# Turning y by 32x32 blocks on VectorE and a trip through device memory, in place of four TensorE transposes

## The chip, the cores and the metric

The kernel runs on one core of one Trainium2 chip. The metric is the device time of one execution, in microseconds (us), as the median of three runs. Five engines work from their own instruction streams and meet at semaphores: TensorE (PE, matmuls and transposes; its weight loads are listed apart as PEld), VectorE (DVE), ScalarE (ACT), GpSimd (POOL) and SyncE (SP, which here only issues transfers). SBUF is the on-chip memory with 128 partitions; PSUM, eight banks of 128x512 f32, is where TensorE writes.

## The reference

A transformer layer on x of shape 32 x 256 x 128 in float32: attention with eight heads, residual and layernorm, then a feed-forward part with ternary weights, residual and layernorm.

```python
x = _layernorm(x + attention(x, Wq, Wk, Wv))        # eight heads, softmax over 256 keys
h = silu(tlin(x, w1_w, w1_s)) * tlin(x, w2_w, w2_s) # 128 -> 512
h = gelu(tlin(h, h1_w, h1_s))                       # 512 -> 512
h = gelu(tlin(h, h2_w, h2_s))                       # 512 -> 512
x = _layernorm(x + tlin(h, w3_w, w3_s))             # 512 -> 128, called y below
```

`tlin(x, w, s)` is `einsum('bsi,oi->bso', x, w) * s`.

## The kernel before, in words

Two batch entries make a pair: 512 tokens. There are 16 pairs. The feed-forward part works on features in partitions and 512 tokens in columns. Its last layer (`layer4`) leaves y of a pair as 128 features x 512 tokens in a PSUM bank. The residual and the second layernorm need tokens in partitions, so y must be turned: four 128x128 blocks, one for each 128 tokens.

The order of work is written out by hand for each engine. `cycle(k)` for k = 1 to 14 interleaves, on TensorE, the attention of pair k, the feed-forward of pair k-1, the late layers of pair k-2 and the turn of y of pair k-3. The other engines have a loop over k with their own lists. `last` is the stretch for pair 15, whose feed-forward is done in two halves; it also turns y of pairs 12, 13 and 14. So 15 pairs have their y turned (12 in the cycles, 3 in the last stretch); pair 15 gets its y with tokens in partitions straight from a matmul.

The path of y of pair f before the change:

- ScalarE `yt_copy(f)` (in cycle f+2) scales the bank of `layer4` into `yt` in SBUF.
- TensorE `turn_y(f)` (in cycle f+3) makes four transposes of `yt` into the bank YT_BANK (bank 3 in the cycles).
- VectorE `y_add(f)` adds the residual x1 in that bank, `stats2_of(f)` takes mean and variance from it, GpSimd `rstd2_of(f)` makes the factor, VectorE `norm2(f)` writes the normalised rows to `y` in SBUF.
- SyncE `store(f)` sends `y` to the output. It also issues the loads `load_res` and `load_xt`, in the order of its loop.

Since bank 3 is used again by `turn_prob(k, 2)`, that step waits for `norm2(k - 3)` (semaphore y_ready). Matmul operands are split into a high part (`_hi`, fp32r) and a remainder (`_lo`, by `minus`), which gives ScalarE and VectorE most of their work: for each bank of results a `_high` copy on ScalarE and a `_low` subtraction on VectorE.

Of the kernel before, what the change touches and what calls it, by code (L numbers as in the profile page):

```python
# [12 lines left out]
P = 128  # L13
# [20 lines left out]
YT_BANK = (3,)  # L34
# [5 lines left out]
def need(eng, sem, value):  # L40

    if value > 0:
        eng.wait_ge(sem, value)
# [20 lines left out]
YT_OTHER = {(12, 0): 6, (13, 0): 5, (14, 0): 0}  # L64
# [10 lines left out]
def layer_kernel(nc, x, x_t, wq_t, wk_t, wv_t, w1_t, w2_t, h1_t, h2_t, w3_t, scales_t, row_t, out):  # L75
# [21 lines left out]
    with ExitStack() as ctx:  # L97
        def sb(name, shape, dt=F32, at=None):
            return (at or ctx).enter_context(nc.sbuf_tensor(name, shape, dt))

        def sem(name):
            return ctx.enter_context(nc.semaphore(name))
# [3 lines left out]

        ident = sb("ident", [P, P])
# [76 lines left out]
        s_l4, s_yt, s_yt_mm, s_yadd = sem("l4_mm"), sem("yt_ready"), sem("yt_mm"), sem("y_added")  # L184
# [51 lines left out]
        def at_bank(table, other, i, n):  # L236
            return bank[other.get((i, n), table[n])]
# [16 lines left out]
        def x1_of(i):  # L254
            return x1[i % 2]

        def tiles_in(psum):
            return psum.rearrange("p (t d) -> p t d", d=D)
# [4 lines left out]
        def sum2_of(f):  # L263
            return tiles_in(at_bank(YT_BANK, YT_OTHER, f, 0)[:, :])

# [18 lines left out]
        def _(sp):  # L284
            def load_xt(i):
                if there(i) and i > 0:
                    sp.wait_ge(s_xt_lo, i)
                    sp.dma_start(xt_in[:, :], x_t[i]).then_inc(s_xin, 16)

            def load_res(i):  # L290
                if there(i) and i > 0:
                    sp.wait_ge(s_radd, 2 * i)
                    sp.dma_start(res[:, :, :], x_rows[i]).then_inc(s_res, 16)

            def store(i):
                if there(i):
                    sp.wait_ge(s_y, i + 1)
                    sp.dma_start(out_rows[i], y[:, :, :]).then_inc(s_yfree, 16)

            def store_half(b):  # L300
                sp.wait_ge(s_y, LAST + b + 1)
                t = slice(b * NT, (b + 1) * NT)
                sp.dma_start(out_rows[LAST][:, t, :], res[:, t, :]).then_inc(s_yfree, 16)
# [17 lines left out]
            for k in range(1, LAST):  # L321
                store(k - 3)
                load_res(k)
                load_xt(k + 2)
            load_res(15)
            store(12)
            store(13)
            store(14)
# [204 lines left out]
        def _(act):  # L533
# [87 lines left out]
            def yt_copy(f):  # L621
                if there(f):
                    act.wait_ge(s_l4, after(f, 2, 2))
                    need(act, s_yt_mm, f)
                    nc.scalar.activation(yt[:, :], at_bank(L4_BANK, L4_OTHER, f, 0)[:, :], ACT.Copy,
                                         scale=scales[:, 4 * KC:4 * KC + 1]).then_inc(s_yt, 1)
# [304 lines left out]
        def _(dve):  # L931
# [88 lines left out]
            def norm(dst, src, tiles, mv, rstd):  # L1020
                for t in tiles:
                    last = nc.vector.tensor_scalar(dst[:, t, :], src[:, t - tiles[0], :], mv[:, t, 0:1], rstd[:, t:t + 1],  # L1022
                                                   ALU.subtract, ALU.mult)
                return last
# [8 lines left out]
            def stats2_of(f):  # L1033
                if there(f):
                    stats(f, sum2_of(f), range(TT), stats2, mv2, s_yadd, f + 1, s_st2, s_mv2)
# [27 lines left out]

            def y_add(f):
                if there(f):
                    dve.wait_ge(s_yt_mm, f + 1)
                    turned = sum2_of(f)
                    nc.vector.tensor_tensor(turned, turned, x1_of(f)[:, :, :], ALU.add).then_inc(s_yadd, 1)

            def norm2(f):  # L1070
                if there(f):
                    need(dve, s_yfree, 16 * f)
                    hold(dve, s_rs2, f + 1)
                    norm(y, sum2_of(f), range(TT), mv2, rstd2).then_inc(s_y, 1)
# [157 lines left out]
            for k in range(1, LAST):  # L1232
# [45 lines left out]
                pt_low(k, 6)  # L1278
                t_low(k + 1, 1)
# [82 lines left out]
            silu(14, 2)  # L1362
            gate(14, 2)
# [36 lines left out]
            norm1(15, 1)  # L1400
            low_half(1, 0, 1)
# [47 lines left out]
        def _(pe):  # L1449
# [156 lines left out]
            def turn_y(f, *readers):  # L1606
                if there(f):
                    pe.wait_ge(s_yt, f + 1)
                    free(*readers)
                    turns(at_bank(YT_BANK, YT_OTHER, f, 0), [yt[:, t * P:(t + 1) * P] for t in range(TT)], s_yt_mm)  # L1610

# [66 lines left out]
            def cycle(k, w):  # L1678
                if k > 1:
# [6 lines left out]
                    turn_y(k - 3, (s_pt_lo, k, J, 1))  # L1686
# [11 lines left out]
                    if k == 2:  # L1698
                        turn_prob(k, 2, (s_pt_lo, k, J, 1))
                    else:  # L1700
                        turn_prob(k, 2, (s_y, k - 3, 1, 1))
# [71 lines left out]
            def last(w):  # L1773
# [3 lines left out]
                turn_y(12, (s_gelu2, 13, KC, 3))  # L1777
# [15 lines left out]
                layer3(13, 2, 0, w, (s_y, 12, 1, 1))  # L1793
# [47 lines left out]
                turn_y(13, (s_gelu2, 14, KC, 2))  # L1841
# [16 lines left out]
                turn_prob(15, 14, (s_y, 13, 1, 1))  # L1858
# [73 lines left out]
                turn_y(14, (s_gelu2, 15, KC, 5))  # L1932
# [166 lines left out]
```

## Time and profile before

| what | value |
|---|---|
| time, median of three runs | 961.9 us (961.13 to 961.94) |
| span of the profiled execution, first to last instruction | 959.9 us |
| the profiled execution's own time | not listed; its span is 2.0 us under the median of the runs |
| TensorE busy | 945.7 us (99%) |
| VectorE, ScalarE, GpSimd busy | 721.8 (75%), 848.1 (88%), 589.0 us (61%) |
| mean granted TensorE clock | 0.997 |

How to read the views. The page gives, for each engine, busy time, share of the span and instructions (x). A timeline row gives start and duration in us, engine, line, operation, output<-inputs and count; what stands in brackets is the idle time of that engine just before it and what ended it. Matmuls are pipelined: one starts before the one ahead of it has ended, so their durations overlap, and what a matmul costs TensorE is the distance from its start to the next start. A row of --lines or of the page's list gives busy us, mean ns of one, then the idle time before them. A row of the windows gives its bounds and its length in us, then busy us and instructions of PE, PEld, DVE, ACT, POOL, the granted clock, the share of the transfer engines and GB/s. One cycle takes 58.47 us, from one `load_xt` issue at 420.11 us to the next at 478.58 us.

### The profile page before, as it was taken

The numbers are of one execution on the slowest core, as the hardware profiler recorded it, in microseconds if no ns is written. First come the engines' busy times: TensorE is split into PE (matmuls) and PEld (weight loads), VectorE is DVE, ScalarE is ACT, GpSimd is POOL, SyncE is SP. The second block draws the span as 40 slices with busy tenths as digits, with TensorE's granted clock in tenths as the row PEclk, the third lists the DMA queues.
The fourth block names the chain that finished last, engine by engine and source line by source line (L and its number), as shares of the span: only waits on it lengthen the run. The fifth ranks groups of instructions, "written<-read, shape, count | busy, mean of one in ns | idle before, by whom it ended". The sixth has DMA issues, their size and how long they took to land.

```text
span 959.9 us, 19722 instructions
## 1 busy us (share of the span) xinstructions
PE 945.7 (99%) x6579; PEld 816.0 (85%) x6579; DVE 721.8 (75%) x1659; ACT 848.1 (88%) x2081; POOL 589.0 (61%) x587
## 2 busy tenths in 40 slices
PE   8999999999999999999999999999999999999996
PEld 6878888888888888888888888888888888888886
DVE  7989486886867778676785867868687786767767
ACT  7978998988989898898988989889899998989963
POOL 7955465656556575575755656566565755656753
PEclk9999999999999999999999999999999999999998
DMA  6000000100001000000100001000010000000000
GB/s 200 12 16 10 12 13 1 35 1 23 13 1 34 2 23 13 9 26 1 28 8 23 13 2 34 1 23 13 1 34 2 23 13 1 23 2 23 1 12 25
DMA packets 22198, 17.89 MB, mean 19 GB/s; under 512 B 1104, under 2 KB 18640, under 8 KB 22096
## 3 DMA queue, kind: packets, MB, share of 16 engines
q1 hardware_dynamic: 22096, 16.59, 5.9%
q8 instruction: 56, 0.92, 0.4%
q14 instruction: 46, 0.38, 0.1%
HBM read 12.40 MB, written 4.19 MB: 17 GB/s over the span
## 4 chain that ended last, share of the span: by engine, by line
PE 96%; DVE 1%; DMA 1%; POOL 1%; issue 0%; SPq 0%; ACT 0%; POOLq 0%; DVEq 0%; ACTq 0%
PE bank L1464 15%; PE bank L1588 13%; PE bank L1587 13%; PE bank L1458 12%; PE bank L1460 12%; PE bank L1459 12%; PE bank L1518 10%; PE bank L1567 3%; PE bank L1568 3%; DMA h_in<-in_h_t 1%; PE bank L1647 1%; PE bank L1648 1%; DMA xt_in<-in_x_t 0%; DVE x L1022 0%; POOL prob L345 0%
## 5 line engine op out<-in xcount | busy, mean ns | idle before, releaser
L345 POOL TENSOR_TENSOR prob<-prob,inv_total 128x512 f32<-128x512 f32 x256 | 264.2, 1043 | 79.2 <-DVE inv_total L991 79.1
L564 ACT ACTIVATE prob<-bank,neg_max 128x256 f32<-128x256 f32 x512 | 241.3, 492 | 10.5 <-DVE neg_max L985 10.2
L985 DVE TENSOR_REDUCE neg_max<-bank 128x2 f32<-128x512 f32 x256 | 170.1, 680 | 88.4 <-PE bank L1518 86.8
L278 DVE TENSOR_TENSOR pt_lo<-bank,pt_hi 128x512 fp32r<-128x512 f32 x256 | 173.2, 682 | 28.5 <-ACT pt_hi L281 27.8
L281 ACT ACTIVATE pt_hi<-bank 128x512 fp32r<-128x512 f32 x256 | 154.4, 611 | 35.4 <-PE bank L1464 28.7
L278 POOL TENSOR_TENSOR even_lo<-gelus,even_hi 128x512 fp32r<-128x512 f32 (+1 forms) x63 | 79.7, 1266 | 128.5 <-ACT even_hi L281 120.6
L1464 PE MATMUL bank<-ident,prob 128*128 128x128 f32 x1024 | 153.6, 275 | 0.7 <-POOL prob L345 0.7
L1458 PE MATMUL bank<-pt_hi,v_hi 128*128 128x256 f32 x512 | 153.8, 300 | 0.0
L1460 PE MATMUL bank<-pt_hi,v_lo 128*128 128x256 f32 x512 | 144.6, 282 | 0.0
L1459 PE MATMUL bank<-pt_lo,v_hi 128*128 128x256 f32 x512 | 144.4, 282 | 0.0
L1464 PEld LDWEIGHTS bank<-ident,prob 128*128 128x128 f32 x1024 | 120.2, 140 | 24.6 <-POOL prob L345 1.1
L278 POOL TENSOR_TENSOR odd_lo<-gated,odd_hi 128x512 fp32r<-128x512 f32 (+1 forms) x64 | 80.0, 1259 | 93.3 <-ACT odd_hi L281 92.4
L564 ACT ACTIVATION_READ_ACCUMULATOR prob<-bank,neg_max 128x1 f32 x512 | 114.6, 224 | 0.0
L278 DVE TENSOR_TENSOR v_lo<-bank,v_hi 128x512 fp32r<-128x512 f32 x128 | 87.1, 680 | 30.8 <-ACT v_hi L281 30.1
L278 POOL TENSOR_TENSOR odd_lo<-gelus,odd_hi 128x512 fp32r<-128x512 f32 (+1 forms) x63 | 79.4, 1270 | 38.7 <-ACT odd_hi L281 36.9
L281 ACT ACTIVATE v_hi<-bank 128x512 fp32r<-128x512 f32 x128 | 77.1, 603 | 27.3 <-PE bank L1460 26.3
L1459 PEld LDWEIGHTS bank<-pt_lo,v_hi 128*128 128x128 f32 x512 | 97.6, 191 | 3.6
L1458 PEld LDWEIGHTS bank<-pt_hi,v_hi 128*128 128x128 f32 x512 | 97.2, 190 | 4.0
L1587 PE MATMUL bank<-even_hi,h_hi 128*128 128x512 f32 x240 | 98.0, 408 | 0.0
L1460 PEld LDWEIGHTS bank<-pt_hi,v_lo 128*128 128x128 f32 x512 | 97.2, 190 | 0.0
L1587 PE MATMUL bank<-odd_hi,h_hi 128*128 128x512 f32 x240 | 97.1, 404 | 0.0
L1588 PE MATMUL bank<-odd_lo,h_hi 128*128 128x512 f32 x240 | 95.3, 397 | 0.0
(150 smaller groups left out, 2380.0 us busy)
## 6 DMA issues: line engine op xcount, KB each, us to landing
xt_in<-in_x_t SPq DMA_DIRECT2D x16, 256.0 KB, 2.6
res<-in_x SPq DMA_DIRECT2D x16, 256.0 KB, 2.9
out_x<-y SPq DMA_DIRECT2D x15, 256.0 KB, 2.4
h_in<-in_h_t SPq DMA_DIRECT2D x2, 1024.0 KB, 9.4
w_in<-in_w_t SPq DMA_DIRECT2D x3, 256.0 KB, 5.4
wv_in<-in_wv_t SPq DMA_DIRECT2D x1, 512.0 KB, 4.6
out_x<-res SPq DMA_DIRECT2D x2, 128.0 KB, 1.8
wq_in<-in_wq_t SPq DMA_DIRECT2D x1, 192.0 KB, 3.7
```

What stands on the lines that cost most here:

```text
L278: return eng.tensor_tensor(dst, src, hi.bitcast(F32), ALU.subtract)
L281: return nc.scalar.activation(dst, src, ACT.Copy)
L345: nc.gpsimd.tensor_tensor(prob[:, s, :, :], prob[:, s, :, :], inv_total[:, u, :].unsqueeze(2).to_broadcast([P, NT, N]), ALU.mult).then_inc ...
L564: last = nc.scalar.activation(prob[:, slot(i, u, RING), nt, :], sc_bank(i, u)[:, nt * N:(nt + 1) * N], ACT.Exp, bias=neg_max[:, u, nt:nt + 1],
L985: nc.vector.tensor_reduce(neg_max[:, u, :], sc_bank(i, u).rearrange("p (t m) -> p t m", m=N), AX.X, ALU.max, negate=True).then_inc(s_max, 1)
L1458: mm(dst, w_hi, m_hi, start=start, stop=False)
L1459: mm(dst, w_hi, m_lo, start=False, stop=False)
L1460: return mm(dst, w_lo, m_hi, start=False, stop=stop)
L1464: last = turn(dst[:, n * P:(n + 1) * P], b, ident[:, :])
L1518: ends.append(mm(sc_bank(i, 2 * g + n)[:, nt * N:(nt + 1) * N], left[rows, t, q], right[rows, t + 1, m], start=(term == 0), stop=(term == 2)))
L1587: mm(dst, w_hi[:, c, cols], m_hi[:, c, :], start=begins, stop=False)
L1588: last = mm(dst, w_hi[:, c, cols], m_lo[:, c, :], start=False, stop=ends and not with_lo)
```

## The change

`yt_copy` writes `yt` with its columns regrouped. VectorE then turns the whole 128x512 tile by independent 32x32 blocks in one instruction (`turn_blocks`, STREAM_TRANSPOSE), into `y`. The blocks then lie in the wrong quarter of the partitions, so SyncE sends `y` to a scratch tensor in device memory (`passing`, one transfer of 256 KB) and, once that has landed, fetches it back in four transfers of 64 KB, one for each quarter of 32 partitions, into `yt` (`exchange_y`). `y_add` now reads `yt` and x1, both in SBUF, and writes `y`; `stats2_of` and `norm2` work on `y` in SBUF. `turn_y`, its bank and the waits on it are gone. `turn_prob(k, 2)` waits for the earlier `pt_low(k, 0)` instead of `norm2`.

The diff, without the removed tables and with the other two `turn_y` calls and changed waits of `last` left out:

```diff
+        passing = nc.dram_tensor("passing", [P, TOK], F32, kind="Internal").ap()
...
+        def by_quad(tile):
+
+            return tile.rearrange("p (q t s) -> p t q s", q=QUADS, s=32)
...
+            def exchange_y(f):
+                if there(f):
+                    sp.wait_ge(s_yblocks, f + 1)
+                    sp.dma_start(passing[:, :], y[:, :, :].rearrange("p t d -> p (t d)")).then_inc(s_yout, 16)
+                    sp.wait_ge(s_yout, 16 * (f + 1))
+                    for c in range(QUADS):
+                        sp.dma_start(yt[c * 32:(c + 1) * 32, :].rearrange("r (a e) -> r a e", e=P),
+                                     passing[:, c * P:(c + 1) * P].rearrange("(a r) e -> r a e", r=32)).then_inc(s_ysent, 16)
...
                 store(k - 3)
                 load_res(k)
                 load_xt(k + 2)
+                exchange_y(k - 2)
             load_res(15)
             store(12)
+            exchange_y(13)
             store(13)
+            exchange_y(14)
             store(14)
...
             def yt_copy(f):
                 if there(f):
                     act.wait_ge(s_l4, after(f, 2, 2))
-                    need(act, s_yt_mm, f)
-                    nc.scalar.activation(yt[:, :], at_bank(L4_BANK, L4_OTHER, f, 0)[:, :], ACT.Copy,
-                                         scale=scales[:, 4 * KC:4 * KC + 1]).then_inc(s_yt, 1)
+                    need(act, s_yadd, f)
+                    nc.scalar.activation(yt[:, :].rearrange("p (c t r) -> p t c r", c=QUADS, r=32),
+                                         at_bank(L4_BANK, L4_OTHER, f, 0)[:, :].rearrange("p (t c r) -> p t c r", c=QUADS, r=32),
+                                         ACT.Copy, scale=scales[:, 4 * KC:4 * KC + 1]).then_inc(s_yt, 1)
...
-                    stats(f, sum2_of(f), range(TT), stats2, mv2, s_yadd, f + 1, s_st2, s_mv2)
+                    stats(f, y, range(TT), stats2, mv2, s_yadd, f + 1, s_st2, s_mv2)
...
+            def turn_blocks(f):
+                if there(f):
+                    dve.wait_ge(s_yt, f + 1)
+                    need(dve, s_yfree, 16 * f)
+                    nc.vector.transpose(y[:, :, :].rearrange("p t d -> p (t d)"), yt[:, :]).then_inc(s_yblocks, 1)
+
             def y_add(f):
                 if there(f):
-                    dve.wait_ge(s_yt_mm, f + 1)
-                    turned = sum2_of(f)
-                    nc.vector.tensor_tensor(turned, turned, x1_of(f)[:, :, :], ALU.add).then_inc(s_yadd, 1)
+                    dve.wait_ge(s_ysent, 16 * QUADS * (f + 1))
+                    nc.vector.tensor_tensor(y[:, :, :].rearrange("p t (q s) -> p t q s", s=32), by_quad(yt[:, :]),
+                                            x1_of(f)[:, :, :].rearrange("p t (q s) -> p t q s", s=32),
+                                            ALU.add).then_inc(s_yadd, 1)
...
-                    need(dve, s_yfree, 16 * f)
                     hold(dve, s_rs2, f + 1)
-                    norm(y, sum2_of(f), range(TT), mv2, rstd2).then_inc(s_y, 1)
+                    norm(y, y, range(TT), mv2, rstd2).then_inc(s_y, 1)
...
                 pt_low(k, 6)
+                turn_blocks(k - 2)
                 t_low(k + 1, 1)
...
             silu(14, 2)
+            turn_blocks(13)
             gate(14, 2)
...
             norm1(15, 1)
+            turn_blocks(14)
             low_half(1, 0, 1)
...
-                    turn_y(k - 3, (s_pt_lo, k, J, 1))
                     layer3(k - 2, 0, 0, w, (s_pt_lo, k - 1, J, 16))
...
-                    if k == 2:
-                        turn_prob(k, 2, (s_pt_lo, k, J, 1))
-                    else:
-                        turn_prob(k, 2, (s_y, k - 3, 1, 1))
+                    turn_prob(k, 2, (s_pt_lo, k, J, 1))
```

How the instructions now stand. TensorE in a cycle, from `turn_prob(k, 1)` on, before (`wv_hi,xt_hi` is `values(k, 1)`, `even_hi,h_hi` is `layer3(k-2, 0, 0)`, `ident,at` is `turn_attention(k-1, 0)`):

```order
L1464 MATMUL bank<-ident,prob 128x128 x3
L1458 MATMUL bank<-wv_hi,xt_hi 128x512 [waits gelu2]
L1459 MATMUL bank<-wv_lo,xt_hi 128x512
L1460 MATMUL bank<-wv_hi,xt_lo 128x512
L1464 MATMUL bank<-ident,yt 128x128 [waits pt_lo,yt_ready]
L1464 MATMUL bank<-ident,yt 128x128 x3
L1587 MATMUL bank<-even_hi,h_hi 128x512 [waits l2_lo0,pt_lo]
L1588 MATMUL bank<-even_lo,h_hi 128x512
L1587 MATMUL bank<-even_hi,h_hi 128x512 [waits l2_lo1]
L1588 MATMUL bank<-even_lo,h_hi 128x512
L1464 MATMUL bank<-ident,at 128x128 [waits gelu2,acc_copied]
```

The same place now:

```order
L1488 MATMUL bank<-ident,prob 128x128 x3
L1482 MATMUL bank<-wv_hi,xt_hi 128x512 [waits gelu2]
L1483 MATMUL bank<-wv_lo,xt_hi 128x512
L1484 MATMUL bank<-wv_hi,xt_lo 128x512
L1611 MATMUL bank<-even_hi,h_hi 128x512 [waits l2_lo0,pt_lo]
L1612 MATMUL bank<-even_lo,h_hi 128x512
L1611 MATMUL bank<-even_hi,h_hi 128x512 [waits l2_lo1]
L1612 MATMUL bank<-even_lo,h_hi 128x512
L1488 MATMUL bank<-ident,at 128x128 [waits gelu2,acc_copied]
```

The four transposes are gone and `layer3` follows `values` directly; nothing else moved there. VectorE in the middle of a cycle, from `gate(k-1, 1)` on, now (before, the row STREAM_TRANSPOSE is missing and the others stand in the same order):

```order
L1075 SCALAR_TENSOR_TENSOR gated<-bank,half_s,gated 128x512 [waits z2_mm,silu]
L280 TENSOR_TENSOR pt_lo<-bank,pt_hi 128x512 [waits pt_hi]
L1083 STREAM_TRANSPOSE y<-yt 128x512 [waits y_stored,yt_ready]
L280 TENSOR_TENSOR t_lo<-bank,t_hi 128x512 [waits t_hi]
L1006 RECIPROCAL inv_total<-total 128x2 [waits exp]
L280 TENSOR_TENSOR v_lo<-bank,v_hi 128x512 [waits v_hi]
L280 TENSOR_TENSOR t_lo<-bank,t_hi 128x512 [waits t_hi]
L1067 SCALAR_TENSOR_TENSOR gated<-tanh_out,bank 128x512 [waits l1_lo0,tanh]
L280 TENSOR_TENSOR pt_lo<-bank,pt_hi 128x512 [waits pt_hi] x2
L1000 TENSOR_REDUCE neg_max<-bank 128x2 [waits scores] x2
```

One VectorE instruction was put in, ahead of `t_low(k+1, 1)`. SyncE in one cycle, now (before, the two `passing` rows and the row x3 are missing):

```order
L300 DMA out_x<-y 128x4x128 [waits y_ready]
L295 DMA res<-in_x 128x4x128 [waits res_added]
L290 DMA xt_in<-in_x_t 128x512 [waits xt_lo]
L305 DMA passing<-y 128x512 [waits y_blocks_turned]
L308 DMA yt<-passing 32x4x128 [waits y_blocks_out]
L308 DMA yt<-passing 32x4x128 x3
```

The five new transfers stand behind the three that were there.

## Rows read from the trace of the kernel before

**Rows 1.** The page: busy us, share of the span, instructions.

```profile
PE 945.7 (99%) x6579; PEld 816.0 (85%) x6579; DVE 721.8 (75%) x1659; ACT 848.1 (88%) x2081; POOL 589.0 (61%) x587
```

**Rows 2.** The windows, one cycle.

```profile
420.11:478.58 58.47, 58.47 (x405) 50.40 (x405) 43.84 (x100) 53.07 (x131) 35.90 (x36) 1.00 0.05 15
```

**Rows 3.** The waits of TensorE: total us, times, longest; the first row.

```profile
PE bank L1962 <- POOL ident L338: 1.5, 1, 1.5
```

**Rows 4.** The tile yt: durations ns min/median/max; who waited.

```profile
L1464 PE MATMUL bank<-ident,yt x60: 270/272/273, 165.2 to 944.0; 128*128 128x128 f32 x60
...
  DVE bank L1068: 17.6, 13
```

**Rows 5.** The timeline of TensorE around `turn_y`.

```profile
457.63 0.60 PE L1464 MATMUL bank<-ident,yt 128*128 128x128 f32 x4
...
458.30 0.40 PE L1588 MATMUL bank<-even_lo,h_hi 128*128 128x512 f32 x1
458.53 0.39 PE L1587 MATMUL bank<-even_hi,h_hi 128*128 128x512 f32 x1
```

**Rows 6.** The groups of VectorE, shapes apart.

```profile
L985 DVE TENSOR_REDUCE neg_max<-bank 128x2 f32<-128x512 f32 x256 | 170.1, 680 | 88.4 <-PE bank L1518 86.8
...
L991 DVE RECIPROCAL inv_total<-total 128x2 f32<-128x2 f32 x256 | 39.5, 155 | 27.7 <-ACT prob L564 26.8
...
L1022 DVE TENSOR_SCALAR y<-bank,mv,rstd 128x128 f32<-128x128 f32 x60 | 20.4, 402 | 0.0
...
L1110 DVE CAST even_hi<-gelus 128x256 fp32r<-128x256 f32 x6 | 1.7, 288 | 2.5 <-ACT gelus L659 2.5
```

**Rows 7.** The timeline of VectorE where `turn_blocks` will stand.

```profile
426.17 0.68 DVE L278 TENSOR_TENSOR pt_lo<-bank,pt_hi 128x512 fp32r<-128x512 f32 x1
426.77 0.68 DVE L278 TENSOR_TENSOR t_lo<-bank,t_hi 128x512 fp32r<-128x512 f32 x1
...
427.72 0.69 DVE L278 TENSOR_TENSOR v_lo<-bank,v_hi 128x512 fp32r<-128x512 f32 x1 [0.20 <-ACT v_hi L281]
...
429.02 0.68 DVE L1052 SCALAR_TENSOR_TENSOR gated<-tanh_out,bank 128x512 f32<-128x512 f32 x1
430.01 1.29 DVE L278 TENSOR_TENSOR pt_lo<-bank,pt_hi 128x512 fp32r<-128x512 f32 x2 [0.31 <-ACT pt_hi L281]
```

**Rows 8.** The timeline of TensorE, `scores(k, 6)`, which waits for that `silu`.

```profile
430.40 0.39 PE L1518 MATMUL bank<-t_hi 64*128 64x256 f32 x2
```

**Rows 9.** Timelines around `norm2`: VectorE, then GpSimd, then TensorE.

```profile
463.48 1.36 DVE L1022 TENSOR_SCALAR y<-bank,mv,rstd 128x128 f32<-128x128 f32 x4
464.76 0.68 DVE L278 TENSOR_TENSOR v_lo<-bank,v_hi 128x512 fp32r<-128x512 f32 x1
...
463.14 1.04 POOL L345 TENSOR_TENSOR prob<-prob,inv_total 128x512 f32<-128x512 f32 x1
...
466.34 0.48 PE L1587 MATMUL bank<-even_hi,h_hi 128*128 128x512 f32 x1
```

**Rows 10.** Timelines of GpSimd and VectorE near the end, both on SBUF.

```profile
948.03 0.74 POOL L278 TENSOR_TENSOR odd_lo<-gelus,odd_hi 128x256 fp32r<-128x256 f32 x1 [1.62 <-DVE odd_hi L1110]
...
948.16 0.75 DVE L1110 CAST odd_hi<-gelus 128x256 fp32r<-128x256 f32 x1 [0.21 <-ACT gelus L659]
```

**Rows 11.** Timelines of the last stretch: VectorE, TensorE, VectorE.

```profile
931.39 0.41 DVE L278 TENSOR_TENSOR x1t_lo<-bank,x1t_hi 128x256 fp32r<-128x256 f32 x1
...
932.04 0.28 PE L1629 MATMUL bank<-x1t_hi,w_hi 128*128 128x256 f32 x1
...
950.66 1.36 DVE L1022 TENSOR_SCALAR y<-bank,mv,rstd 128x128 f32<-128x128 f32 x4
```

**Rows 12.** The transfers: count, KB each, median us to landing.

```profile
out_x<-y SPq DMA_DIRECT2D x15, 256.0 KB, 2.4
...
wk_in<-in_wk_t SPq DMA_DIRECT2D x1, 64.0 KB, 3.1
```

**Rows 13.** The timeline of VectorE, `y_add(13)`.

```profile
909.00 0.70 DVE L1068 TENSOR_TENSOR bank<-bank,x 128x512 f32<-128x512 f32 x1 [2.69 <-PE bank L1464]
```

More of the change, by code:

```diff
@@ L33 @@
 L4_BANK = (0,)
-YT_BANK = (3,)
 V_ORDER = ((0, 0), (1, 0), (0, 1), (1, 1), (2, 0), (3, 0), (2, 1), (3, 1))
@@ L63 @@
 L4_OTHER = {(14, 0): 6}
-YT_OTHER = {(12, 0): 6, (13, 0): 5, (14, 0): 0}
+QUADS = P // 32
 X1T_HALF = (6, 5)
@@ L183, in layer_kernel @@
         s_1hi, s_1lo, s_2hi, s_2lo, s_3hi, s_3lo = (sems(f"l{n}_{s}") for n in (1, 2, 3) for s in ("hi", "lo"))
-        s_l4, s_yt, s_yt_mm, s_yadd = sem("l4_mm"), sem("yt_ready"), sem("yt_mm"), sem("y_added")
+        s_l4, s_yt, s_yadd = sem("l4_mm"), sem("yt_ready"), sem("y_added")
+        s_yblocks, s_yout, s_ysent = sem("y_blocks_turned"), sem("y_blocks_out"), sem("y_quads_landed")
         s_ve2, s_rs2, s_y = sem("var_eps2"), sem("rstd2"), sem("y_ready")
@@ L261, in sum1_of @@
             return tiles_in(at_bank(AT_BANK, AT_OTHER, i, b)[:, 0:N])
-        def sum2_of(f):
-            return tiles_in(at_bank(YT_BANK, YT_OTHER, f, 0)[:, :])
+        def by_quad(tile):
+            return tile.rearrange("p (q t s) -> p t q s", q=QUADS, s=32)
         def sum2_half(b):
@@ L1604, in layer4 @@
                            with_lo, s_3lo, True, s_l4, False, readers)
[L1606 to L1610, printed above, removed]
             def turn_flag(*readers):
@@ L1776, in last @@
                 times_v(14, 12)
-                turn_y(12, (s_gelu2, 13, KC, 3))
                 times_v(14, 13)
@@ L1792, in last @@
                 turn_prob(15, 2, (s_v_lo, 15, VT, 4))
-                layer3(13, 2, 0, w, (s_y, 12, 1, 1))
+                layer3(13, 2, 0, w, (s_gelu2, 13, KC, 3))
                 turn_prob(15, 3, (s_gelu3, 13, KC, 2))
@@ L1840, in last @@
                 turn_prob(15, 11, (s_gelu2, 14, KC, 1))
-                turn_y(13, (s_gelu2, 14, KC, 2))
                 times_v(15, 8)
@@ L1857, in last @@
                 layer3(14, 3, 0, w, (s_gelu2, 14, KC, 4))
-                turn_prob(15, 14, (s_y, 13, 1, 1))
+                turn_prob(15, 14, (s_gelu2, 14, KC, 2))
                 times_v(15, 12)
@@ L1931, in last @@
                 layer2_half(1, 3, 3, w)
-                turn_y(14, (s_gelu2, 15, KC, 5))
                 layer3_half(0, 3, 3, w)
```

## The prediction

> **What bounds the kernel now.** I read the busy shares first. TensorE is busy for 945.7 of 959.9 us, ScalarE for 88%, VectorE for 75%, GpSimd for 61% [rows 1]. A share over the whole run hides stages, so I then took one cycle alone, 58.47 us long: TensorE is busy for all of it, ScalarE for 53.07, VectorE for 43.84, GpSimd for 35.90 [rows 2]. The table of waits says the same from the other side: the longest wait of TensorE in the whole run is 1.5 us, before its first matmul [rows 3]. So in the cycles TensorE never waits, and the time is the sum of what TensorE issues. An instruction taken from it shortens the run by its issue time, as long as every other engine can still deliver in time.
>
> **What the four transposes cost.** Each is listed with 272 ns, 60 of them [rows 4], which would be 16.3 us. That is not what they cost, since matmuls overlap. The timeline tells it: the first of the four starts at 457.63, the second matmul behind them at 458.30, the third at 458.53, which gives 0.23 us as the distance of two 128x512 matmuls [rows 5]. Without the transposes the first matmul behind would start at 457.63 and the second at 457.63 + 0.23 = 457.86. They now start 458.30 - 457.86 = 0.44 us later. That is the price of a whole `turn_y`, the slower first matmul behind it included. I use it for all 15 places: 15 x 0.44 = 6.6 us, of which 14 (6.2 us) lie ahead of the last 30 us of the run, and one in them.
>
> **What waits does this remove?** The wait of `turn_prob(k, 2)` on `norm2(k-3)` costs TensorE nothing today (it has no waits in the cycle [rows 2]), so its removal brings nothing. `y_add` lets VectorE idle for 17.6 us in 13 waits [rows 4], but VectorE is not the bound; this idle time becomes cover.
>
> **What is added to VectorE in mid-cycle.** One block transpose of 128x512 f32 per pair. The trace has no such operation. From below: VectorE's smallest group here is 155 ns [rows 6]. From above: the only thing in the trace that re-lays 256 KB across partitions without TensorE is a transfer, 2.4 us to landing [rows 12]; VectorE has no slower single row than that. The nearest rows are its other passes over 128x512 f32, 0.68 us in duration [rows 6] and 0.60 us from start to start (426.17 to 426.77) [rows 7]. I take 0.60. Its inputs are ready: `yt_copy(k-2)` must have ended before TensorE may start `query_or_key(k+1, 0)`, and that stands ahead of `turn_prob(k, 6)`, whose result the `pt_low` in front of the transpose needs; and the store of the pair before left in the beginning of the same cycle. So it waits for nothing, and only its own length counts. Queued behind it are `t_low(k+1, 1)`, `v_low(k, 5)`, `t_low(k+1, 2)` and `silu(k-1, 2)`. VectorE is idle for 0.20 us before that `v_low` [rows 7]. The silu ends at 429.02 + 0.68 = 429.70 and TensorE needs it for `scores(k, 6)` at 430.40 [rows 7, 8], a slack of 0.70. Together 0.90 us of cover against 0.60. Behind that silu comes another idle time of 0.31 us [rows 7], and there the rest, 0.60 - 0.20 - 0.31 = 0.09, is nearly gone. So I cost it at nothing. Above 0.90 us each further microsecond would be one of TensorE's waits, in each cycle; the far bound of 2.4 would cost 1.5 us a cycle.
>
> By the Trainium skill ("VectorE: DVE Perf Modes", section "The three transpose paths") VectorE turns 128x128 in 311 ns, and only within 32x32 blocks, as this change uses it. No row here shows it; four such pieces would be 1.24 us if nothing of it is fixed cost, an estimate from that page, and then 0.34 us a cycle would come through and the run would take about 960.2 us, which falls to the first rival below.
>
> **The trip through device memory.** SyncE's order in a cycle is store, load, load, then the new five, and it waits between them only for `turn_blocks` and for the first transfer to land. Nothing else is queued until the next cycle's store. Length: 2.4 us out, then three issues of about 0.4 us and a 64 KB transfer of 3.1 us [rows 12]: about 6.7 us. It starts at about 427.4 and `y_add` comes at about 457 in the next cycle, so 23 us are to spare. In the last stretch the shortest distance is that of pair 13: `turn_blocks(13)` behind `silu(14, 2)` near 896, landed near 903, and `y_add(13)` ran at 909.00, held until then by TensorE [rows 13]. Zero for TensorE everywhere; SyncE and the transfer engines are nearly empty.
>
> **The add, the statistics and the norm in SBUF.** `y_add` keeps its one pass (0.60 us) and no longer waits. The norm is four instructions, 1.36 us together from PSUM [rows 9]. From SBUF it may be shorter: a 128x256 CAST with both sides in SBUF takes 288 ns where a 128x128 norm from PSUM takes 402 [rows 6]. By that row four would be at most 4 x 0.29 = 1.2 us. On the other side the trace shows that VectorE and GpSimd can hold each other up on SBUF: one such CAST took 0.75 us in place of 0.29, begun 0.13 us after a GpSimd instruction of 0.74 us and ended 0.14 us after it [rows 6, 10]. `norm2` starts at 463.48 while a GpSimd `norm` runs from 463.14 to 464.18 [rows 9]. Bounds: -0.2 us (no meeting) to +0.7 us (held until 464.18). Behind it stands `v_low(k, 2)`, which ends at 464.76 + 0.68 = 465.44; TensorE wants it at 466.34 for `layer3(k-2, 3, 0)` [rows 9], a slack of 0.90. Either bound is inside, so zero for TensorE.
>
> The Trainium skill ("SBUF — State Buffer", section "Who interferes with whom") has a rule for this: VectorE and GpSimd share one pair of ports, a VectorE instruction that uses both, or has two SBUF inputs against a GpSimd instruction that reads SBUF, takes it as a lock, and the later of the two blocks fully. Rows 10 agree. By that rule the new `y_add` and `norm2` meet GpSimd, the old ones, with an operand in PSUM, did not; by the slack above it changes nothing unless two such holds fall together, which is the first rival.
>
> **The last stretch.** `turn_blocks(14)` stands right behind `norm1(15, 1)`, where VectorE has little idle time and short pieces. Its 0.60 us pushes, among others, `x1t_low_half(1)`, which ends at 931.39 + 0.41 = 931.80, while TensorE takes its result at 932.04 [rows 11]: slack 0.24, so 0.60 - 0.24 = 0.36 us lost. Against that, the last `turn_y` gives 0.44, and `norm2(14)` at 950.66 is on the chain that ends last [rows 11]; from SBUF it gives 0 to 0.5, and I take 0.2. Net of the last stretch: 0.36 - 0.44 - 0.2 = about -0.3.
>
> **The sum.** -6.2 - 0.3 = -6.5 us. On the profiled span: 959.9 - 6.5 = 953.4. The median of the runs is 2.0 above the span, and nothing outside the span changes: 961.9 - 6.5 = 955.4 us.
>
> **Rivals.**
> - *The gain is partly given back to VectorE's holds.* GpSimd's `norm` holds `norm2` until 464.18, and GpSimd's next instructions take turns with the four pieces, or the ScalarE copy with its regrouped output is slower; `v_low(k, 2)` then ends over 0.9 us later than now. For it speaks rows 10, against it that two delays must add up. At 0.2 us a cycle over 12 cycles: +2.4, so 957.8 us. A transpose of 1.1 us in place of 0.60 would give back as much by itself.
> - *The freed time turns into waits elsewhere.* ScalarE is the second busiest engine; if its hand-over points were as tight as TensorE's, TensorE would just wait. Against it: 53.07 of 58.47 us [rows 2] leaves it 5.4 us, twelve times the 0.44. Then no change: 961.9.
> - *The block transpose is slow.* If a pass of 128x512 takes 2.4 us, 1.5 us of it come through to `scores(k, 6)` in each of 14 cycles' places: 14 x 1.5 = +21 - 6.5, so 976 us, slower. It decides from 0.90 + 0.44 = 1.34 us on, where what comes through is more than what is saved. Against it stands only that all of VectorE's passes over this shape take the same 0.68 us [rows 6].
> - *Busy time is the right measure.* Then all 16.3 us go, 945.6. Against it are the starts in rows 5.
> - *The exchange comes too late*, so the change doesn't deliver y when `y_add` wants it: VectorE would stand still. With 23 us to spare this needs transfers four times as long as in rows 12; its chance is 0.01, for a time near 961.9.
>
> **Chances.** Forecast (954 to 957) 0.64; partly given back 0.15; freed time into waits 0.07; slow transpose 0.07; more gain than forecast by the last norm and small covers (953 to 954) 0.04; busy time 0.02; exchange late 0.01. A measurement of this kernel can tell about 0.2% (1.9 us) from no change. The forecast, the better case, busy time and most of the partly given back lie below 960.0: faster 0.85. Within 0.2%: 0.08. Slower: 0.07. The range: the forecast and the rival beside it hold 0.83 with the small gains; with the bounds of the last norm (0.5) below and repeated small waits above, 953.3 to 960.3 us.
>
> **What would show it.** Right: no `ident,yt` rows on TensorE; the cycle 58.03 us from one `load_xt` to the next; TensorE still without waits in it; a STREAM_TRANSPOSE row of about 0.68 us, `scores(k, 6)` not waiting for VectorE; `y_add` with no idle time before it and `norm2` at 1.2 us or with single pieces stretched beside GpSimd. Wrong: a STREAM_TRANSPOSE over 1.3 us and TensorE waiting for `gated` or `pt_lo` right behind it; TensorE waiting for `v_lo` in `layer3`; or a cycle still 58.47 us long.

## The result and the profile after

The kernel before took 961.3 us (median of 5 runs, 961.1 to 961.9), the changed one 958.0 us (957.4 to 958.1): 0.9961 of the time, 95% interval 0.9949 to 0.9973. A second set of runs, beside other runs of the kernel before, gave 958.1 against 961.7, ratio 0.9961 (0.9947 to 0.9974). So the change is faster, by 3.3 to 3.6 us; 6.5 were forecast. The profiled executions have spans of 959.95 and 956.16 us, 3.8 apart; that pair is the one that the traces below compare.

The page's busy line after, which answers to [rows 1]:

```profile
PE 941.0 (98%) x6519; PEld 811.2 (85%) x6519; DVE 732.6 (77%) x1674; ACT 846.2 (88%) x2081; POOL 588.9 (62%) x587
```

The 60 transposes are gone from TensorE and 15 instructions have come to VectorE. The same cycle as in [rows 2], from one `load_xt` to the next (columns: length, then busy time and count of TensorE, its weight loads, VectorE, ScalarE, GpSimd, then clock, DMA share, GB/s):

```profile
418.05:476.11 58.06, 58.06 (x402) 50.05 (x401) 44.35 (x101) 52.93 (x131) 35.88 (x36) 1.00 0.08 24
```

58.06 against 58.47: the cycle is 0.41 us shorter (0.42 on the mean of the eleven from one `load_xt` to the next), TensorE still has no gap in it, and VectorE has 0.5 us more to do. That is close to the forecast of 0.44; so most of what is missing is missing outside the cycles. The table of TensorE's waits (total us, times, longest) has three rows that matter; the first is [rows 3] again, the other two are absent from that table of the kernel before:

```profile
PE bank L1973 <- POOL ident L352: 1.5, 1, 1.5
...
PE bank L1488 <- DVE v_lo L280: 0.8, 1, 0.8
...
PE bank L1689 <- ACT gelus L674: 0.2, 1, 0.2
```

The tile y, all 15 pairs (durations ns min/median/max, first and last start):

```profile
L1037 DVE TENSOR_SCALAR y<-y,mv,rstd x60: 331/338/1077, 171.1 to 948.2; 128x128 f32<-128x128 f32 x60
L1083 DVE STREAM_TRANSPOSE y<-yt x15: 698/700/704, 134.4 to 925.3; 128x512 f32<-128x512 f32 x15
...
L1088 DVE TENSOR_TENSOR y<-yt,x x15: 681/734/1309, 164.6 to 940.1; 128x512 f32<-128x512 f32 x15
```

The transpose always takes 0.70 us. The add and the norm, which now read SBUF, mostly take 0.73 and 0.34 us, but have maxima of 1.31 and 1.08. Aligning the starts of the same TensorE matmuls in both traces shows where the gain comes and goes (times of the changed kernel): each `turn_y` removed from a cycle moves all that follows 0.42 us forward, the three behind them 0.41 to 0.45; by 859 us 4.99 are gained, behind the `turn_y(12)` place at 860 5.42. Then 0.95 to 0.98 are lost at once, where `turn_prob(15, 2)` waits for `v_low(15, 3)`; 0.5 at 926 to 928; 0.9 between 940 and 946; at TensorE's last matmul 3.9 remain, at the end of the span 3.8.

The first loss. VectorE of the kernel before at `norm2(12)`:

```profile
872.83 1.35 DVE L1022 TENSOR_SCALAR y<-bank,mv,rstd 128x128 f32<-128x128 f32 x4
874.09 0.68 DVE L278 TENSOR_TENSOR v_lo<-bank,v_hi 128x512 fp32r<-128x512 f32 x1
```

GpSimd of the kernel before, then of the changed one, at the same place of the program (two `norm` of prob in a row):

```profile
872.60 2.04 POOL L345 TENSOR_TENSOR prob<-prob,inv_total 128x512 f32<-128x512 f32 x2 [0.66 <-DVE inv_total L991]
```

```profile
867.22 2.04 POOL L359 TENSOR_TENSOR prob<-prob,inv_total 128x512 f32<-128x512 f32 x2 [0.29 <-DVE inv_total L1006]
```

VectorE of the changed kernel, and then TensorE:

```profile
867.45 2.40 DVE L1037 TENSOR_SCALAR y<-y,mv,rstd 128x128 f32<-128x128 f32 x4
869.78 0.68 DVE L280 TENSOR_TENSOR v_lo<-bank,v_hi 128x512 fp32r<-128x512 f32 x1
```

```profile
870.60 0.63 PE L1488 MATMUL bank<-ident,prob 128*128 128x128 f32 x4 [0.77 <-DVE v_lo L280]
```

Both kernels meet the same 2.04 us of GpSimd with the same four `norm` pieces of VectorE. With the operand in PSUM they take 1.35 us, in SBUF 2.40, and GpSimd's time is the same. The second pair of this kind is `y_add(14)`. Before, GpSimd and then VectorE:

```profile
944.44 0.74 POOL L278 TENSOR_TENSOR even_lo<-gelus,even_hi 128x256 fp32r<-128x256 f32 x1 [1.52 <-DVE even_hi L1110]
```

```profile
944.48 0.69 DVE L1068 TENSOR_TENSOR bank<-bank,x 128x512 f32<-128x512 f32 x1
```

After, GpSimd and then VectorE:

```profile
940.07 0.74 POOL L280 TENSOR_TENSOR even_lo<-gelus,even_hi 128x256 fp32r<-128x256 f32 x1 [1.53 <-DVE even_hi L1131]
```

```profile
940.11 1.25 DVE L1088 TENSOR_TENSOR y<-yt,x 128x512 f32<-128x512 f32 x1
941.28 0.95 DVE L280 TENSOR_TENSOR odd_lo<-gelus,odd_hi 128x256 fp32r<-128x256 f32 x1
```

The add is 0.56 us longer, and the `odd_lo` behind it, now under GpSimd's next instruction, takes 0.95 where it took 0.41. ScalarE then waits for VectorE, at 942.32 for that `odd_lo` and at 945.57 for a later one:

```profile
942.32 0.84 ACT L674 ACTIVATE gelus<-bank,scales 128x256 f32<-128x256 f32 x2 [1.32 <-DVE odd_lo L280]
...
945.57 0.84 ACT L674 ACTIVATE gelus<-bank,scales 128x256 f32<-128x256 f32 x2 [0.93 <-DVE odd_lo L280]
```

and TensorE waits for ScalarE at 946.10. That is so far only a reading of timelines; the experiments test it.

### The profile page after: what moved, and what is told of

Same layout as the page of the kernel before. It is cut to its first block, busy times and chain, and to the rows that moved or that the text cites. A ratio compares the mean times of both kernels' runs of the same rounds, so it can differ in the third digit from the quotient of the medians.

```text
span 956.2 us, 19691 instructions
## 1 busy us (share of the span) xinstructions
PE 941.0 (98%) x6519; PEld 811.2 (85%) x6519; DVE 732.6 (77%) x1674; ACT 846.2 (88%) x2081; POOL 588.9 (62%) x587
## 4 chain that ended last, share of the span: by engine, by line
PE 94%; DVE 2%; DMA 1%; issue 1%; ACT 1%; POOL 0%; SPq 0%; POOLq 0%; DVEq 0%; ACTq 0%
PE bank L1488 14%; PE bank L1612 13%; PE bank L1611 13%; PE bank L1482 12%; PE bank L1484 12%; PE bank L1483 12%; PE bank L1542 11%; PE bank L1591 3%; PE bank L1592 3%; DMA h_in<-in_h_t 1%; PE bank L1665 1%; PE bank L1666 1%; DVE y L1037 0%; DMA xt_in<-in_x_t 0%; DVE odd_lo L280 0%
```

## The experiments

Each was timed five times (the doubled block transpose eleven times) beside the kernel before. "Gain" is the median against the changed kernel's 958.1 (958.0 in its first set). Medians can tell some 0.5 us at best here (the five times of one kernel lie up to 1.8 us apart), so each reading also gives the shift of TensorE's starts at the place in question, in the one trace of each kernel. That is free of what the start-up of a single execution does: at 100 us, with nothing yet different between these programs, the traces lie from 0.93 us ahead of the changed kernel's to 0.87 behind it.

| kernel | median us | ratio to before (95%) | gain |
|---|---|---|---|
| changed | 958.1 | 0.9961 (0.9947 to 0.9974) | |
| norm2(12) later | 957.1 | 0.9949 (0.9935 to 0.9963) | 1.0 |
| turn_blocks(14) later | 957.6 | 0.9956 (0.9943 to 0.9970) | 0.6 |
| y_add(14) earlier | 957.5 | 0.9954 (0.9940 to 0.9967) | 0.6 |
| all three | 955.6 | 0.9933 (0.9920 to 0.9947) | 2.6 |
| no turn, no exchange | 957.6 | 0.9956 (0.9942 to 0.9969) | 0.6 |
| sum of pair 12 in PSUM | 956.7 | 0.9945 (0.9932 to 0.9959) | 1.5 |
| that, and two moves | 955.6 | 0.9936 (0.9922 to 0.9950) | 2.6 |
| all sums in PSUM | 956.6 | 0.9949 (0.9935 to 0.9962) | 1.5 |
| that, and two moves | 956.0 | 0.9937 (0.9923 to 0.9950) | 2.2 |
| turn_y twice, on before | 968.5 | 1.0066 (1.0052 to 1.0080) | |
| block transpose twice | 962.5 | 1.0007 (0.9998 to 1.0016) | -4.4 |

**norm2(12) later.**

```
-            norm2(12)
             v_low(15, 3)
+            norm2(12)
```

> The changed kernel with norm2(12) and v_low(15, 3) exchanged in VectorE's list. Theory (the steady cycles gave 0.44 us per turn, and about 2.3 us were lost at three places of the last stretch; the first is norm2(12), 2.40 us beside GpSimd's normalization at 867.22, which delays v_low(15, 3) and cost TensorE 0.98 us): v_low(15, 3) now runs about 867.5, TensorE's 0.77 us wait at 870.60 is gone, and the kernel takes 0.6 to 1.0 us less than the changed one, about 957.2. Rival A (norm2(12) is long but the loss comes from elsewhere, such as the exchange or the copy by ScalarE): no difference, 958.0. Rival B (the delay only moves to what now stands behind norm2(12), stats1_of(14, 1) and t_low(15, 7)): less than 0.3 us gained, and a wait of TensorE on t_lo or x a little later.

TensorE's start is 0.95 us earlier from 870.98 on (times of the changed kernel), 0.86 at the end, and the row with `v_lo` is gone from its waits. (The missing 0.1 comes between 930 and 940 us; a second trace of the unaltered changed kernel differs from the first by as much there.) VectorE there:

```profile
868.41 0.69 DVE L280 TENSOR_TENSOR v_lo<-bank,v_hi 128x512 fp32r<-128x512 f32 x1 [0.91 <-ACT v_hi L283]
869.02 1.11 DVE L1037 TENSOR_SCALAR y<-y,mv,rstd 128x128 f32<-128x128 f32 x4
```

Here `norm2` begins near the end of GpSimd's work (867.19 to 869.23) and takes 1.11 us, less than the 1.35 from PSUM. Neither rival holds: the loss was this delay, and it did not move on.

**turn_blocks(14) later.**

```
             norm1(15, 1)
-            turn_blocks(14)
...
             silu_half(1, 1)
+            turn_blocks(14)
             gate_half(1, 1)
```

> The changed kernel with turn_blocks(14) moved in VectorE's list from behind norm1(15, 1) to ahead of gate_half(1, 1), where VectorE idles 0.72 us at about 930.1. Theory (0.4 us of TensorE's time is lost at 926.2 to 927.6 because the 0.70 us transpose stands ahead of low_half(1, 0, 1)): 0.3 to 0.5 us less than the changed kernel, about 957.6; the exchange, some 6.7 us, then ends at about 937, still ahead of y_add(14). Rival (that place costs nothing that reaches the end): 958.0, no difference.

TensorE gains 0.26 us at 926.73 and 0.25 more by 927.80, 0.51 together, which is all that was lost there against the kernel before; 0.36 had been predicted as the cost of this place. (This execution's smaller span, 954.8, has another 0.9 us from its start-up.) SyncE had the exchange out at 929.29 and the four loads at 931.34, in time for `y_add(14)`.

**y_add(14) earlier.**

```
             high_half(2, 1, 1)
+            y_add(14)
             high_half(2, 1, 2)
             high_half(3, 0, 0)
-            y_add(14)
```

> The changed kernel with y_add(14) moved ahead of high_half(2, 1, 2), where VectorE idles 1.97 us at 937.7. Theory (y_add(14) took 1.25 us at 940.11 beside GpSimd's even_lo and the high and low halves behind it made ScalarE and then TensorE wait, 0.9 us by TensorE's start at 946): 0.5 to 0.9 us less than the changed kernel, about 957.3. Rival A (the last layers are late for another reason, GpSimd's and VectorE's subtractions holding each other whatever stands there): within 0.2 us of 958.0. Rival B (the exchange is late and y_add(14) waits in its new place): slower than 958.0.

VectorE and GpSimd in this kernel:

```profile
937.08 0.69 DVE L1088 TENSOR_TENSOR y<-yt,x 128x512 f32<-128x512 f32 x1
...
939.67 0.86 DVE L280 TENSOR_TENSOR odd_lo<-gelus,odd_hi 128x256 fp32r<-128x256 f32 x1
```

```profile
937.25 1.11 POOL L280 TENSOR_TENSOR even_lo<-gelus,even_hi 128x256 fp32r<-128x256 f32 x1 [4.11 <-DVE even_hi L1131]
```

The add comes first now and takes 0.69; GpSimd's `even_lo`, begun 0.17 us into it, takes 1.11 in place of 0.74. So the later of the two is held, whichever it is. This execution is 0.56 us ahead from its start-up, and TensorE is 1.19 ahead by 946.10, so 0.63 are gained. This is the lower part of what was expected: the `odd_lo` behind still meets GpSimd and takes 0.86, so that part of the loss stays.

**All three.**

> The three moves together: norm2(12) behind v_low(15, 3), turn_blocks(14) ahead of gate_half(1, 1), y_add(14) ahead of high_half(2, 1, 2). Theory (the three losses add): 1.6 to 2.3 us less than the changed kernel, 955.7 to 956.4, so about 5.3 us less than the kernel before. Rival (the end is set by one chain, and what one move frees the next wait takes): no better than the best of the three alone. The exchange of batch pair 14 would end at about 937, and y_add(14) stands at about 937.5: if it is late, y_add(14) shows a wait on the transfers.

TensorE's shifts in the one trace: 0.95 at 870.98, 0.51 at 927, 0.56 at 944 to 946, 2.0 together; the span is 2.2 us shorter once the start-up's 0.17 is taken off. The losses are separate and add. By the median 2.6 us are gained, 0.1 us past the expected range. `y_add(14)` ran at 936.08 with no idle time ahead of it, so the later exchange was not late.

**turn_y twice, on the kernel before.**

```
+                    for t in range(TT):
+                        turn(at_bank(YT_BANK, YT_OTHER, f, 0)[:, t * P:(t + 1) * P], yt[:, t * P:(t + 1) * P], ident[:, :])
                     turns(at_bank(YT_BANK, YT_OTHER, f, 0), [yt[:, t * P:(t + 1) * P] for t in range(TT)], s_yt_mm)
```

> The kernel before with the four TensorE transposes of turn_y made twice in each batch pair: 60 more transposes. Theory (a transpose costs TensorE its distance to the next start, 0.11 us, and each 0.11 us reaches the end): +0.44 us for each of 15 pairs, 6.6 us more than before, about 967.9. Rival (the busy time of 272 ns each counts): +16 us, about 977.6. Second rival (the four transposes lay in time that TensorE had anyway, and the gain of the change came from something else): within 1 us of 961.3.

968.45 against 961.88: 6.6 us for 15 more sets, 0.44 each (TensorE's starts move by 0.43 per set), and the cycle:

```profile
422.54:481.46 58.92, 58.92 (x410) 50.86 (x409) 43.86 (x100) 53.03 (x131) 35.88 (x36) 1.00 0.05 15
```

58.92 - 58.47 = 0.45 (0.43 on the mean of eleven cycles). The start distance is the price, not the 272 ns; and the kernel before pays it in full everywhere.

**The block transpose twice.**

```
+                    nc.vector.transpose(y[:, :, :].rearrange("p t d -> p (t d)"), yt[:, :]).then_inc(s_first, 1)
+                    dve.wait_ge(s_first, f + 1)
                     nc.vector.transpose(y[:, :, :].rearrange("p t d -> p (t d)"), yt[:, :]).then_inc(s_yblocks, 1)
```

> The changed kernel with the VectorE transpose made twice in each batch pair, the second behind a wait for the first: some 0.7 us more of VectorE in each cycle. Theory (VectorE's idle time of about 0.9 us in mid-cycle covers the one transpose of 0.6 us, and 0.3 us is left): 0.3 to 0.5 us more in each of 12 cycles and 0.5 to 1 us in the last stretch, 4 to 7 us more than the changed kernel, 962 to 965. Rival A (VectorE is 77% busy and has room anyway): within 0.5 us of 958.0. Rival B (nothing was covered, each transpose costs its whole time already): 0.7 us in each of 15 pairs, 10 us more, 968.

962.5, 4.4 us more. VectorE, then TensorE at `scores(k, 6)`, then the cycle:

```profile
425.81 0.70 DVE L1083 STREAM_TRANSPOSE y<-yt 128x512 f32<-128x512 f32 x1
426.55 0.71 DVE L1085 STREAM_TRANSPOSE y<-yt 128x512 f32<-128x512 f32 x1
427.18 0.65 DVE L280 TENSOR_TENSOR t_lo<-bank,t_hi 128x512 fp32r<-128x512 f32 x1
```

```profile
429.74 0.39 PE L1544 MATMUL bank<-t_hi 64*128 64x256 f32 x2 [0.19 <-DVE gated L1067]
```

```profile
419.17:477.50 58.33, 58.14 (x402) 50.06 (x401) 44.88 (x102) 52.91 (x131) 35.87 (x36) 1.00 0.08 24
```

The two take 1.37 us from first start to the `t_lo` behind, and the cycle is 0.27 us longer than with one. So the cover is about 1.1 us, where 0.90 had been worked out; and the wait comes where it was foretold, on the `silu` that `scores(k, 6)` needs, 13 times, 2.5 us in all. The 0.27 a cycle are just under the 0.3 to 0.5 expected, the whole time is inside its range.

**No turn, no exchange** (y_add reads the regrouped copy as it is).

> The changed kernel without the VectorE transpose and without the five transfers of the exchange: y_add reads the regrouped copy as it is, so the turning of y is left out of the computation. All else stands, the sum in SBUF too. Theory (in the cycles the transpose and the exchange are covered, and what was lost is norm2(12) and y_add(14) held by GpSimd, which stays): 0.3 to 0.6 us less than the changed kernel, from turn_blocks(14)'s place, about 957.5. Rival (the transpose or the transfers cost what is missing of the forecast): 2 us or more less, 956 or below.

957.55, and behind the start-up TensorE's only shifts against the changed kernel are 0.51 us at 927, the place of `turn_blocks(14)`, and 0.19 at 944 to 946. The 0.19 is not the transposes' doing: it comes back in the next experiment too, which keeps them. Its `norm2(12)` still takes 2.40 us and `turn_prob(15, 2)` still waits 0.8 for `v_lo`. A cycle takes 58.06 us, as with them. The 15 transposes and 75 transfers together cost 0.6 us of the whole run by the medians (0.5 by the shifts), and nothing in the cycles.

**The sum of pair 12 alone in PSUM.**

```
+            return tiles_in(bank[6][:, :]) if f == 12 else y
...
+                    if f == 12:
+                        dve.wait_ge(s_gelu2, after(13, KC, 3))
...
-                layer3(13, 2, 0, w, (s_gelu2, 13, KC, 3))
+                layer3(13, 2, 0, w, (s_y, 12, 1, 1))
```

> The changed kernel with the sum of batch pair 12 alone written to a PSUM bank, as all sums were in the kernel before: norm2(12) reads PSUM, and layer3(13, 2, 0) waits for it again; y_add(12) first waits for the copy of the bank's former content. The order of the work is that of the changed kernel. Theory (norm2(12) took 2.40 us because it reads and writes SBUF beside GpSimd's normalization): norm2(12) takes about 1.35 us beside the same GpSimd work, and the kernel 0.6 to 1.0 us less than the changed one, about 957.2. Rival (its length has to do with its place beside GpSimd, whatever its operand): norm2(12) stays above 2 us and the time at 958.0.

VectorE, then GpSimd:

```profile
867.74 1.35 DVE L1040 TENSOR_SCALAR y<-bank,mv,rstd 128x128 f32<-128x128 f32 x4
869.01 0.68 DVE L283 TENSOR_TENSOR v_lo<-bank,v_hi 128x512 fp32r<-128x512 f32 x1
```

```profile
867.51 2.04 POOL L362 TENSOR_TENSOR prob<-prob,inv_total 128x512 f32<-128x512 f32 x2 [0.26 <-DVE inv_total L1009]
```

Same order, same neighbour, only the operand's memory differs: 1.35 in place of 2.40 us, and TensorE 0.95 us earlier at 870.98. Another 0.19 comes at 944 to 946, with `y_add(14)` still at 1.24 us: four BATCH_NORM_AGGREGATE of pair 14 take 0.32 us to the start of the next instruction where the changed kernel's traces have 0.52. Why they differ stays open. The median's 1.5 is above the sum; the rest is within what the medians tell.

**That sum in PSUM, with the two moves.**

> The changed kernel with the sum of batch pair 12 in PSUM, turn_blocks(14) ahead of gate_half(1, 1) and y_add(14) ahead of high_half(2, 1, 2). Measured so far by themselves against the changed kernel's 958.0: -1.4, -0.5, -0.5 us by the medians. Theory (separate losses, which add): 2.2 to 2.8 us less than the changed kernel, 955.2 to 955.8. Rival (they overlap): no less than the 956.7 of the sum in PSUM alone.

955.57: within the expected range, and level with the three moves.

**All sums in PSUM.**

```
-                    nc.vector.tensor_tensor(y[:, :, :].rearrange("p t (q s) -> p t q s", s=32), by_quad(yt[:, :]),
+                    need(dve, *{12: (s_gelu2, after(13, KC, 3)), 13: (s_gelu2, after(14, KC, 2)),
+                                14: (s_gelu2, after(15, KC, 5))}.get(f, (s_pt_lo, after(f + 3, J, 1))))
+                    nc.vector.tensor_tensor(sum2_of(f).rearrange("p t (q s) -> p t q s", s=32), by_quad(yt[:, :]),
```

> The changed kernel with all 15 sums of y and x1 written to the PSUM banks of the kernel before, and TensorE waiting for norm2 again where it did before: the part of the change that puts the sum into SBUF is undone, the VectorE transpose and the exchange stay. Theory (only norm2(12), and the end of the last stretch, lost anything by reading SBUF; in the cycles norm2 takes 1.3 us either way and lies off TensorE's path): the same as with the sum of pair 12 alone in PSUM, 956.4 to 957.0, norm2 at 402 ns a piece everywhere and norm2(14) 1.36 us instead of 1.67. Rival (the sum in SBUF gains or loses in each cycle, through the bank that it leaves free): more than 0.5 us away from 956.7.

956.59, as with pair 12 alone. All 60 pieces are alike:

```profile
L1042 DVE TENSOR_SCALAR y<-bank,mv,rstd x60: 393/402/410, 170.3 to 946.1; 128x128 f32<-128x128 f32 x60
```

and the cycle (417.29 to 475.35 by its `load_xt`) is 58.06 us, as in the changed kernel. So putting the sum into SBUF brings and costs nothing in the cycles, and costs 1 us at pair 12. Two more things show in this trace. `norm2(14)` takes 1.37 us again, and from its start to the end of the run 9.00 us pass in place of 9.31; against this, TensorE loses 0.2 us at 888 to 894, for a reason left open. And `y_add(14)`, which still reads both its inputs from SBUF and only writes to PSUM, is held as before. VectorE, then GpSimd:

```profile
938.58 1.25 DVE L1095 TENSOR_TENSOR bank<-yt,x 128x512 f32<-128x512 f32 x1
```

```profile
938.54 0.74 POOL L285 TENSOR_TENSOR even_lo<-gelus,even_hi 128x256 fp32r<-128x256 f32 x1 [1.53 <-DVE even_hi L1138]
```

So it is an input in PSUM that spares VectorE the hold, not the output there.

**All sums in PSUM, with the two moves.**

> All sums in PSUM as in the run beside it, and turn_blocks(14) ahead of gate_half(1, 1) and y_add(14) ahead of high_half(2, 1, 2). Theory: 955.0 to 955.8, the same as with pair 12 alone in PSUM and the two moves, or up to 0.3 us less, by norm2(14). Rival: 956.5 or above.

955.95, 0.15 above the expected range. `norm2(14)` takes 1.36 us in its trace, but no further gain shows in the time; 0.4 us from its neighbour is within the noise of the runs.

**The changed kernel again.**

> The changed kernel itself again, beside the three others on one chip, since the differences looked for are half a microsecond and the earlier runs of it were made beside other runs. Expected: 957.4 to 958.6, 3.3 to 3.9 us less than the kernel before. If it is below 957.4, the differences of the experiments against it are smaller by as much.

958.13. Its trace and the first one's agree in TensorE's starts within 0.1 us from 858 us to the end, which is what makes shifts of 0.2 us readable.

## Why the prediction was right, and where it was off

The direction, the mechanism of the gain and the cycle were right; 955.4 was forecast and 958.0 measured, inside the range, above the likeliest case's own 954 to 957. That the time fell inside the range is in part luck: the range reached up so far for small waits in every cycle, and those did not come; the losses came from a few passes behind the cycles, which the sum had at nothing, at a small gain or too low.

- *The price of turn_y.* 0.44 us by rows of two decimals. Doubling it costs 0.43 to 0.44, and every removed one gives 0.42 in the aligned traces (0.41 to 0.45 for the last three): 6.3 us for 15 in place of 6.6, so 0.3 of the missing.
- *The transpose in mid-cycle costs nothing.* Shown: removing it with the exchange changes nothing in the cycles. It moves the `t_lo` behind it by 0.62 us (424.69 to 425.31) for the 0.60 taken. The cover was put at 0.90 and is about 1.1. Two readings beside it were loose: VectorE's smallest group of the whole trace takes 141 ns, not 155, and one of its passes over 128x512 takes 0.75 us, not 0.68; neither enters the sum. The estimate from the Trainium skill ("VectorE: DVE Perf Modes", "The three transpose paths"), 1.24 us, was well above the measured 0.70; the page gives its 311 ns for bf16, which the prediction left out, while this tile is float32.
- *The exchange.* 6.7 us forecast. SyncE issued it at 425.42, the loads began 2.04 us later, the last of them was issued 1.32 us behind the first and landed 2.0 us after that: 5.3 us (5.3 to 7.0 over the 15 pairs). It cost nothing in the cycles, as said. The copy on ScalarE with regrouped columns takes 0.77 us, as the plain one did.
- *The cycle.* 58.03 forecast, 58.06 measured (58.05 to 58.07). This is the price of turn_y again.
- *The add and norm in SBUF: the step that failed.* "Either bound is inside, so zero for TensorE" was worked out at `norm2` of one cycle, where GpSimd's `norm` is a single instruction, and was carried over to all 15. It holds for the cycles: there the first of the four pieces is held, mostly to 0.54 us, and the four still take 1.31, since an unheld piece takes 0.34 from SBUF. But `norm2(12)` in the last stretch stands beside two `norm` in a row and ahead of a `v_low` with hardly any slack: 1.05 us longer (above the bound of +0.7), 0.95 to 0.98 lost. `y_add(14)`, taken as "one pass (0.60 us)", was held too: moving it away gave 0.6 back, of some 0.9 lost there. Being held is not enough for a loss: `y_add(13)` took 1.31 us and `norm2(13)` 1.58, and TensorE lost nothing there.
- *The last stretch.* `turn_blocks(14)`: 0.36 forecast, 0.51 measured. `norm2(14)`: 0.2 was to be gained; it took 1.67 us, held by GpSimd, where 1.36 was, so 0.3 was lost. By luck nearly nothing of this shows against the kernel before, which has an idle 0.31 us behind its `norm2(14)` that the changed one has not (the profile names nothing that it waits for); from the start of `norm2(14)` to the end of the run 9.29 and 9.31 us pass. The kernel before there:

```profile
953.79 0.18 DVE L1018 BATCH_NORM_AGGREGATE mv<-stats 128x2 f32<-128x6 f32 x1 [0.31 <-issue]
```

Together: 0.3 (the price of turn_y) + 0.95 + 0.9 + 0.15 (`turn_blocks(14)`) + 0.3 (behind TensorE's last matmul: 0.1 lost, 0.2 forecast as gain) = 2.6 us, and the spans came 3.8 apart where 6.5 were forecast, 2.7 us less. The places of `norm2(12)`, `turn_blocks(14)` and `y_add(14)` are shown by their experiments (0.95, 0.5 and 0.6 us by the shifts). Of the 0.9 at 940 to 946, 0.2 stand at the four aggregates and come back in traces that leave `y_add(14)` where it is, so they are not its cost; that share and the part of `norm2(14)` are read from the traces alone.

The rival "partly given back to VectorE's holds" named the mechanism and nearly the time (957.8), but put it at 0.2 us in each cycle. In the cycles nothing is given back. The other rivals fell: no waits of TensorE on ScalarE in a cycle, no slow transpose, no late exchange, and busy time would have made doubled turns cost 16 us.

The rule of the Trainium skill ("SBUF — State Buffer", "Who interferes with whom"), by which the later of VectorE and GpSimd is blocked, agrees with the pairs shown here: VectorE later (2.40 against 1.35; 1.25 against 0.69), GpSimd later (1.11 against 0.74), `norm2` with its input in PSUM not held, and `y_add(14)` with two inputs in SBUF held even when it writes to PSUM. Not every meeting holds, though: beside GpSimd's `rstd` over 128x2 values (0.73 us from 462.10) the last two pieces of `norm2` took their usual 0.34 us. The prediction applied the rule to both passes, but priced a hold at one place only.

## What to carry over

When a change gives an instruction another memory or engine as its neighbour, look at every place where it runs, above all the few irregular ones at the end, and not only at one cycle: 12 cycles gave nearly what was forecast, and a few passes outside them took 2.5 of the 6.3 us back. Take matmuls at their start distance, and cover as idle time up to the next consumer on the critical engine. Where a pass must run beside GpSimd and something urgent is queued behind it, keep its input in PSUM or let the urgent work go first; here either gave back 1 us at `norm2(12)`, and with two more moves the kernel takes 955.6 us, against 961.8 for the kernel before and 958.1 for the changed one.

## What the runs showed of the hardware

- A VectorE 32x32 block transpose of 128x512 f32 in SBUF takes 0.70 us, hardly more than a subtraction of that shape (0.68).
- A 128x128 norm with two scalars by pointer takes 338 ns from SBUF by the median and 402 ns from PSUM, but from SBUF up to 1.08 us beside GpSimd, with a maximum of 410 ns from PSUM in 60.
- Beside two successive GpSimd instructions (2.04 us together) four such norms over SBUF took 2.40 us, two of them held (0.89 and 1.08 us), and GpSimd was not slowed.
- An add of 128x512 f32 with both inputs in SBUF took 1.25 us beside a GpSimd instruction of 0.74 us begun just before it, whether it wrote to SBUF or to PSUM; with one input in PSUM it took 0.69.
- A 256 KB transfer from SBUF to device memory and four of 64 KB back each landed in 2.0 us by the median, below the 3.1 us of [rows 12] for a 64 KB load at the start of the run.
